# Both norms' reciprocal roots of a step in one GpSimd power operation, with shifts, transposes and row transfers moved to fit

## The chip, the cores and the metric

The kernel runs on one core of one Trainium2 chip. The core has five engines with their own instruction queues: TensorE (PE in the profile, its weight loads PEld), VectorE (DVE), ScalarE (ACT), GpSimd (POOL) and SyncE (SP, which here only issues DMAs). Engines wait for one another through semaphores. The metric is the device time of one execution in microseconds (us), as the median of several runs; lower is better.

## The reference, cut to what matters

64 sequences of 125 tokens with 128 features come out of a strided linear layer; then an attention block with a softplus in place of the softmax, and a mixture of experts, each behind a layer norm with a residual sum:

```python
h = tok(x)                                      # (64, 125, 128)
h = h + attn(layernorm(h))                      # first norm
h = h + ffn(layernorm(h))                       # second norm; 2 shared experts, 8 routed, top 2

def _layernorm(x, axis=-1, eps=1e-05):
    m = jnp.mean(x, axis=axis, keepdims=True)
    v = jnp.var(x, axis=axis, keepdims=True)
    return (x - m) / jnp.sqrt(v + eps)
```

## The kernel before, in words

The kernel has two stages. The first, attention, ends some 226 us into the span. The 64 sequences are worked in 16 groups of four (`GROUP`, `NG`), and each engine runs a software pipeline over steps: the list given to `pipeline` names a function and its lag, and at step i each function handles group i + lag, in the order of the list. Every engine executes its list strictly in that order. The second stage runs the shared and routed experts (pairs of units, PE with DVE and ACT) and ends with the gathered rows being added on DVE (`combine`, L1287).

In a step i of the first stage these things matter here. On DVE: `rope_q(i)` (L1071), `h2_out(i-1)` (L1101, adds the attention output to the residual), `stats2(i-1)` (L1034), `shift1(i+1)` (L1061), `moments2(i-1)` (L1041), `rope_qs(i)` (L1071, L1085), `shift2(i-1)` (L1066), `rope_k(i)` (L1071 twice, L1091), some weight splitting in steps 3 to 7 (`w1_low`, `w2_low`, L1116), `x_split(i-1)` (L1109, L1111), routing of a part in steps 7 to 10, 13 and 14, `weights(i)` (L1096), and `stats1(i+2)`, `moments1(i+2)` for the group two steps ahead. On POOL: `rstd2(i-1)` (L492, L494), from step 9 on scatters of the first part's rows (`scatter_some`, L499: one in step 9, then five a step), and `rstd1(i+2)` (L485, L487). Each `rstd` adds epsilon to the variance and then raises it to the power -0.5, on 125 partitions by 4 columns. On ACT: `ln_out(i+1)` (L831, four activations that apply the first norm with the shift and the root), `x_norm(i-1)` (L839, the same for the second norm), `v_out(i)` (L856), `ln_t_out(i+1)` (L846), the softplus (L819, L823, L825), `h_out(i+2)` (L850), `x_t_out`, `logits_out`, and `w_high` in steps 2 to 6. On PE: `qk_rest(i)` (L605, L606, L608), `v_mm(i)` (L554, L618), `t1(i+1)` (L593, transposes what `ln_out` wrote), `h_first(i+2)` (L554, L566, a quarter of the first layer of a later group), `s_mm(i)` (L627, L631, the scores), `h_rest(i+2)` (L566), `t2`, `lg`, `q_first(i+1)` (L601) and `pv(i)` (L639), whose result `h2_out` of the next step reads.

The first norm's root for group i+1 is thus worked out at the end of step i-1, right behind `moments1`; the second norm's root for group i-1 is worked out in the middle of step i, between `moments2` and `shift2`.

Scatters move 125 rows each to the slots of their experts in DRAM. The first part has 40 of them, the three parts 128. SP loads tiles of the first part once its scatters have landed, PE starts to transpose these tiles (L733) at 287.4 us, and at the end POOL gathers the results with 128 transfers (L508).

Of the kernel before, what the change touches and what calls it, by code (L numbers as in the profile page):

```python
# [5 lines left out]
F32 = mybir.dt.float32  # L6
# [3 lines left out]
ALU = mybir.AluOpType  # L10
# [23 lines left out]
PART_B = [n * GROUP for n in PART_GROUPS]  # L34
# [29 lines left out]
def build(nc, d, out):  # L64
# [4 lines left out]
    with ExitStack() as ctx:  # L69
        def sb(name, shape, dt):  # L70
            return ctx.enter_context(nc.sbuf_tensor(name, shape, dt))
# [4 lines left out]
        def sem(name):  # L76
            return ctx.enter_context(nc.semaphore(name))
# [46 lines left out]
        gatew = sb("gatew", [P, E], F32)  # L124
        b1 = sb("b1", [P, NE * FC], F32)
        b2 = sb("b2", [P, E, D], F32)
        epsc = sb("epsc", [P, 2, GROUP], F32)
        onesf = sb("onesf", [1, T], F32)
        keep = [sb(f"keep{h}", [P, E, n], BF16) for h, n in enumerate(PART_B)]
        zeros = sb("zeros", [P, ZROWS * 2 * D], F16)  # L130
# [27 lines left out]
        bias_rest = work[0:1, 4 * P:4 * P + 4 * D].rearrange("p (r n) -> p r n", r=4)  # L158
        bias_late = work[0:1, 4 * P + 4 * D:4 * P + 8 * D].bitcast(BF16).rearrange("p (k r n) -> p k r n", k=2, r=4)
        st1 = sb("st1", [P, GROUP, 6], F32)  # L160
        mv1 = sb("mv1", [P, GROUP, 2], F32)
        rs1 = sb("rs1", [P, GROUP], F32)
        ve1 = sb("ve1", [P, GROUP], F32)
        sh1 = sb("sh1", [P, GROUP], F32)
        ln = carve(GROUP * D).rearrange("p (b n) -> p b n", b=GROUP)
        ln_t = carve(GT)
# [4 lines left out]
        sp = carve(GT)  # L171
        wei = carve(GT)
        st2 = sb("st2", [P, GROUP, 6], F32)
        mv2 = sb("mv2", [P, GROUP, 2], F32)
        rs2 = sb("rs2", [P, GROUP], F32)
        ve2 = sb("ve2", [P, GROUP], F32)
        sh2 = sb("sh2", [P, GROUP], F32)
        xn = carve(GROUP * D).rearrange("p (b n) -> p b n", b=GROUP)
        xt_all = sb("xt_all", [P, 2, B * T], F16)
# [52 lines left out]
        s_x, s_xa = sem("x_loaded"), sem("x_alternate_loaded")  # L232
        s_h_mm = sem("h_products")
        s_h = sem("h_stored")
        s_st1a, s_st1, s_ve1, s_rs1, s_sh1, s_ln = (sem(n) for n in ("ln1_stats", "ln1_moments", "ln1_var_eps", "ln1_rstd", "ln1_shift", "ln1_done"))
        s_t1, s_lnt = sem("ln1_transposed"), sem("ln1_t_stored")
        s_qk, s_rp, s_rope = sem("qk_products"), sem("rope_parts"), sem("rope_done")
        s_v_mm, s_v = sem("v_products"), sem("v_stored")
        s_s, s_abs, s_exp, s_lnp, s_wei = (sem(n) for n in ("scores", "score_abs", "score_exp", "score_log", "weights_done"))
        s_pv, s_h2 = (sem(n) for n in ("pv_products", "h2_done"))  # L240
        s_st2a, s_st2, s_ve2, s_rs2, s_xn = (sem(n) for n in ("ln2_stats", "ln2_moments", "ln2_var_eps", "ln2_rstd", "ln2_done"))
        s_xhi, s_xlo = (sem(n) for n in ("x_high", "x_low"))
        s_t2, s_xt, s_lg_mm, s_lg = (sem(n) for n in ("x_transposed", "x_t_stored", "gate_products", "logits_stored"))
        s_whi, s_wlo = sem("w_high"), [sem(f"w{n + 1}_low") for n in range(2)]
# [53 lines left out]
        def part_of(g):  # L298
            return sum(g >= n for n in PART_FIRST[1:PARTS])
# [140 lines left out]
        def _(pool):  # L440
            eng = pool
# [37 lines left out]
                    eng.wait_ge(s_sqsum, k - 1)  # L479
                    nc.gpsimd.tensor_tensor(ssq_sum[:], ssq_sum[:], ssq[:, :, k], ALU.add).then_inc(s_sqsum, 1)  # L480

            def rstd1(g):
                done(eng, s_st1, g + 1)
                done(eng, s_ln, g)
                nc.gpsimd.tensor_tensor(ve1[0:T], mv1[0:T, :, 1], epsc[0:T, 0], ALU.add).then_inc(s_ve1, 1)  # L485
                done(eng, s_ve1, g + 1)
                nc.gpsimd.tensor_tensor(rs1[0:T], ve1[0:T], epsc[0:T, 1], ALU.pow).then_inc(s_rs1, 1)  # L487

            def rstd2(g):
                done(eng, s_st2, g + 1)  # L490
                done(eng, s_xn, g)
                nc.gpsimd.tensor_tensor(ve2[0:T], mv2[0:T, :, 1], epsc[0:T, 0], ALU.add).then_inc(s_ve2, 1)  # L492
                done(eng, s_ve2, g + 1)
                nc.gpsimd.tensor_tensor(rs2[0:T], ve2[0:T], epsc[0:T, 1], ALU.pow).then_inc(s_rs2, 1)  # L494
# [18 lines left out]
            def start_scatter(h):  # L513
                eng.wait_ge(s_routed, h + 1)
                eng.wait_ge(s_zero[h], 16 * PART_TILES[h] * TILE // CLEAR)
                eng.wait_ge(s_xlo, PART_FIRST[h + 1])

            first_step = ROUTE_STEP[0] + 2
            per_step = [1] + [5] * (NG - 1 - first_step)

            def scatter_some(i):
                if i == first_step:
                    start_scatter(0)
                before = sum(per_step[:i - first_step])
                for n in range(per_step[i - first_step]):
                    scatter(before + n)

            pipeline([(rstd2, -1), (sum_squares, 0, at(1)), (scatter_some, 0, at(first_step, NG - 1)), (rstd1, 2), (split_biases, 0, at(-1))])
            for n in range(sum(per_step), PART_B[0] * TOP):
                scatter(n)  # L530
            for h in range(1, PARTS):
# [14 lines left out]
        def _(pe):  # L546
            eng = pe
# [433 lines left out]
        def _(dve):  # L981
            eng = dve
# [240 lines left out]
            def routing(i):  # L1223
                for h, step in enumerate(ROUTE_STEP):
# [173 lines left out]
```

## Time and profile before

| | |
|---|---|
| median of 3 runs | 685.07 us (682.99 to 688.38) |
| the profiled execution | 684.17 us, of which the span from first to last instruction is 682.3 us |
| busy in the span | PE 94%, PEld 82%, DVE 84%, ACT 77%, POOL 65% |
| mean granted TensorE clock | 0.979 of full speed |
| chain that ended last | PE 71%, DVE 18%, ACT 4%, issue 3%, DMA 2% |

Busy shares are means over both stages. A row of the timeline gives start and length in us, the engine, the line of the kernel, the operation, the tiles out<-in with shapes, how many instructions are merged in it, and in brackets how long the engine had been idle before and what ended that.

### The profile page before, as it was taken

How to read it: one execution, taken by the hardware profiler on the slowest of the kernel's cores; microseconds unless marked ns; L12 is line 12 of the kernel's file. 1: busy time of each engine (PE TensorE's matmuls, PEld its weight loads, DVE VectorE, ACT ScalarE, POOL GpSimd, SP SyncE). 2: the span in 40 equal slices, each digit the busy share in tenths (PEclk: the TensorE clock that was granted, in tenths of full speed). 3: DMA queues.
4: the chain of work that ended last, by engine and by line, in shares of the span. 5: the costliest groups of instructions: out<-in, count | busy, mean ns of one | idle time of the engine just before them, and what ended most of it. 6: DMA issues, size and time to landing. Idle time of an engine off the chain costs nothing.

```text
span 682.3 us, 20161 instructions
## 1 busy us (share of the span) xinstructions
PE 644.6 (94%) x7198; PEld 561.8 (82%) x7198; DVE 573.6 (84%) x1122; ACT 526.8 (77%) x1055; POOL 445.7 (65%) x349
## 2 busy tenths in 40 slices
PE   6889999899997889999999999999999999999994
PEld 5566767676765779899999999999999989999994
DVE  1468999898697679888888888889999989999996
ACT  1867877556654868988888888888888888888882
POOL 2422121126766668886888885888888888888881
PEclk9979999899998889999999999999999999999998
DMA  9767466232211111134444444444444342222222
GB/s 336 251 175 253 139 219 197 77 95 67 77 26 25 30 48 37 44 95 124 126 129 131 129 131 113 127 125 129 129 127 128 100 110 73 51 66 52 65 51 58
DMA packets 101485, 76.15 MB, mean 112 GB/s; under 512 B 20935, under 2 KB 96651, under 8 KB 101134
## 3 DMA queue, kind: packets, MB, share of 16 engines
q1 hardware_dynamic: 79680, 57.15, 27.8%
q0 software_dynamic: 20544, 16.68, 9.9%
q8 instruction: 62, 1.02, 0.6%
q10 hardware_dynamic: 1166, 1.03, 0.5%
q14 instruction: 33, 0.27, 0.1%
HBM read 39.19 MB, written 35.36 MB: 109 GB/s over the span
## 4 chain that ended last, share of the span: by engine, by line
PE 71%; DVE 18%; ACT 4%; issue 3%; DMA 2%; ACTq 1%; DVEq 0%; POOL 0%
PE y_ps L717 10%; PE y_ps L718 9%; PE y_ps L719 9%; PE pre_ps L704 9%; PE pre_ps L703 9%; PE pre_ps L705 9%; DVE flow L1071 4%; PE y_ps L566 4%; PE xp_ps L733 3%; DVE st L1034 2%; DMA flow<-in_rowb 2%; PE pre_ps L639 2%; PE xp_ps L631 2%; ACT flow L932 2%; DVE flow L1262 2%
## 5 line engine op out<-in xcount | busy, mean ns | idle before, releaser
L932 ACT ACTIVATE flow<-pre_ps,b,down 128x256 f32<-128x256 f32 (+1 forms) x608 | 292.6, 562 | 30.3 <-PE pre_ps L705 11.2
L508 POOL DMA_INDIRECT rows_all<-y_slots,pos x128 | 207.2, 1618 | 42.3 <-issue 38.4
L499 POOL DMA_INDIRECT x_slots<-rows_all,pos x128 | 189.6, 1481 | 54.1 <-issue 42.7
L717 PE MATMUL y_ps<-whi,flow 128*128 (+1 forms) x1216 | 217.2, 222 | 6.4 <-DVE flow L1262 6.3
L718 PE MATMUL y_ps<-wlo,flow 128*128 (+1 forms) x1216 | 215.5, 221 | 0.0
L719 PE MATMUL y_ps<-whi,flow 128*128 (+1 forms) x1216 | 215.5, 221 | 0.0
L1262 DVE SCALAR_TENSOR_TENSOR flow<-flow,up 128x1024 f16<-128x1024 f32 (+1 forms) x152 | 192.4, 1265 | 0.4
L1255 DVE TENSOR_SCALAR flow<-flow,up 128x1024 f16<-128x1024 f32 (+1 forms) x152 | 124.0, 816 | 44.3 <-ACT flow L932 31.8
L717 PEld LDWEIGHTS y_ps<-whi,flow 128*128 128x128 f16 (+1 forms) x1216 | 140.0, 115 | 12.8 <-DVE flow L1262 7.8
L718 PEld LDWEIGHTS y_ps<-wlo,flow 128*128 128x128 f16 (+1 forms) x1216 | 140.2, 115 | 1.0
L719 PEld LDWEIGHTS y_ps<-whi,flow 128*128 128x128 f16 (+1 forms) x1216 | 140.3, 115 | 0.0
L703 PE MATMUL pre_ps<-xr_t,whi 128*128 128x256 f16 x352 | 95.9, 273 | 0.0
L704 PE MATMUL pre_ps<-xr_t,whi 128*128 128x256 f16 x352 | 95.9, 273 | 0.0
L705 PE MATMUL pre_ps<-xr_t,wlo 128*128 128x256 f16 x352 | 95.9, 273 | 0.0
L703 PE MATMUL pre_ps<-xt_all,whi 128*128 128x250 f16 x256 | 69.7, 272 | 0.0
L704 PE MATMUL pre_ps<-xt_all,whi 128*128 128x250 f16 x256 | 69.7, 272 | 0.0
L705 PE MATMUL pre_ps<-xt_all,wlo 128*128 128x250 f16 x256 | 69.5, 271 | 0.0
L946 ACT ACTIVATE xr_t<-xp_ps 128x512 f16<-128x512 f16 x88 | 52.5, 597 | 17.3 <-PE xp_ps L733 16.8
L485 POOL TENSOR_TENSOR ve<-mv,epsc 125x4 f32<-125x4 f32 x16 | 3.2, 201 | 91.5 <-DVE mv L1041 91.3
L831 ACT ACTIVATE flow<-h_all,sh,rs 125x128 f32<-125x128 f32 x64 | 26.3, 482 | 37.3 <-DVE sh L1061 37.3
L1071 DVE SCALAR_TENSOR_TENSOR flow<-pre_ps,colb,rope 128x500 f32<-128x500 f32 x64 | 45.0, 723 | 1.0 <-PE pre_ps L601 0.6
L1034 DVE BATCH_NORM_STATS2 st<-h_all 125x6 f32<-125x128 f32 x128 | 27.9, 280 | 19.9 <-ACT h_all L850 18.3
(177 smaller groups left out, 1115.1 us busy)
## 6 DMA issues: line engine op xcount, KB each, us to landing
x_slots<-zeros SPq DMA_DIRECT2D x44, 256.0 KB, 4.7
xr_in<-x_slots SPq DMA_DIRECT2D x88, 128.0 KB
y_slots<-flow SPq DMA_DIRECT2D x88, 128.0 KB
flow<-in_x SPq DMA_DIRECT2D x8, 750.0 KB, 5.2
h_all<-in_x SPq DMA_DIRECT2D x12, 375.0 KB, 5.0
out<-h_all SPq DMA_DIRECT2D x16, 250.0 KB
rows_all<-in_rw SPq DMA_DIRECT2D x1, 2048.0 KB, 13.2
x_slots<-rows_all,pos POOLq DMA_INDIRECT x128, 3.2
```

Source lines behind the costliest of these rows:

```text
L499: nc.gpsimd.indirect_dma_start(x_slots[h], bass.IndirectOffsetOnAxis(ap=pos[0:T, b, k:k + 1], axis=0), rows_all[0:T, b, :], None).then_inc ...
L508: nc.gpsimd.indirect_dma_start(gat[0:T, g % GBUF, b, k, :], None, y_slots[h], bass.IndirectOffsetOnAxis(ap=pos[0:T, g * GROUP + b, k:k + 1 ...
L703: nc.tensor.matmul(dst, hi, x_hi, start=True, stop=False)
L704: nc.tensor.matmul(dst, hi, x_lo, start=False, stop=False)
L705: last = nc.tensor.matmul(dst, lo, x_hi, start=False, stop=True)
L717: nc.tensor.matmul(dsts[t], h, hi, start=first and f == 0, stop=False)
L718: nc.tensor.matmul(dsts[t], h, lo, start=False, stop=False)
L719: last = nc.tensor.matmul(dsts[t], l, hi, start=False, stop=final and f == FC - 1 and (first or t == 1))
L932: last = nc.scalar.activation(gel[:, par, f * TILE:f * TILE + n], pre_ps[:, par, f // 2, (f % 2) * TILE:(f % 2) * TILE + n], ACT.Gelu, bia ...
L1071: nc.vector.scalar_tensor_tensor(rparts[:, n].rearrange("p (b t) -> p b t", t=T), src[:, 0:GT].rearrange("p (b t) -> p b t", t=T), colb[:, ...
L1255: nc.vector.tensor_scalar(high, g, up[:, 1:2], None, ALU.mult).then_inc(s_hhi, 1)
L1262: nc.vector.scalar_tensor_tensor(low, g, up[:, 1:2], high, ALU.mult, ALU.subtract).then_inc(s_hlo, 1)
```

## The change

The two variances of a step lie side by side in one tensor `mv`, so do roots and sums. One function `rstds(i)` takes the place of `rstd1` and `rstd2`: it waits for the moments of both norms (group i+1 of the first, group i-1 of the second) and issues one addition and one power over 125x8 elements in steps 1 to 14; in steps -1 and 0 (first norm only) and 15 and 16 (second only) it has 125x4. On POOL it stands first in the step, ahead of the squares, the scatters and the splitting of biases. Scatters go from five to six a step. On DVE `shift1` moves from ahead of `moments2` to behind `rope_qs`, right ahead of `shift2`, and both wait for the same semaphore. On PE `h_first` moves ahead of `t1` for the groups from 2 on.

```diff
-            def rstd1(g):
-                done(eng, s_st1, g + 1)
-                done(eng, s_ln, g)
-                nc.gpsimd.tensor_tensor(ve1[0:T], mv1[0:T, :, 1], epsc[0:T, 0], ALU.add).then_inc(s_ve1, 1)
-                done(eng, s_ve1, g + 1)
-                nc.gpsimd.tensor_tensor(rs1[0:T], ve1[0:T], epsc[0:T, 1], ALU.pow).then_inc(s_rs1, 1)
...
+            def rstds(i):
+                if i + 1 < NG:
+                    done(eng, s_st1, i + 2)
+                    done(eng, s_ln, i + 1)
+                if i > 0:
+                    done(eng, s_st2, i)
+                    done(eng, s_xn, i - 1)
+                c = slice(0 if i + 1 < NG else 1, 2 if i > 0 else 1)
+                nc.gpsimd.tensor_tensor(ve[0:T, c], mv[0:T, c, :, 1], epsc[0:T, 0, c], ALU.add).then_inc(s_ve, 1)
+                done(eng, s_ve, i + 2)
+                nc.gpsimd.tensor_tensor(rs[0:T, c], ve[0:T, c], epsc[0:T, 1, c], ALU.pow).then_inc(s_rs, 1)
...
-            per_step = [1] + [5] * (NG - 1 - first_step)
+            per_step = [1] + [6] * (NG - 1 - first_step)
...
-            pipeline([(rstd2, -1), (sum_squares, 0, at(1)), (scatter_some, 0, at(first_step, NG - 1)), (rstd1, 2), (split_biases, 0, at(-1))])
+            pipeline([(rstds, 0, range(-1, NG + 1)), (sum_squares, 0, at(1)), (scatter_some, 0, at(first_step, NG - 1)), (split_biases, 0, at(-1))])
...
-            pipeline([(qk_rest, 0), (ranks_early, 0), (v_mm, 0), (h_first, 2, at(0, 1)), (h_rest, 2, at(0, 1)), (t1, 1), (h_first, 2, at(2, NG - 1)), (s_mm, 0), (h_rest, 2, at(2, NG - 1)), ...
+            pipeline([(qk_rest, 0), (ranks_early, 0), (v_mm, 0), (h_first, 2, at(0, 1)), (h_rest, 2, at(0, 1)), (h_first, 2, at(2, NG - 1)), (t1, 1), (s_mm, 0), (h_rest, 2, at(2, NG - 1)), ...
...
             def shift1(g):
                 done(eng, s_ln, g)
-                done(eng, s_rs1, g + 1)
+                done(eng, s_rs, g + 1)
...
             def shift2(g):
                 done(eng, s_xn, g)
-                done(eng, s_rs2, g + 1)
+                done(eng, s_rs, g + 3)
...
-            pipeline([(fold_out, 0, at(-1)), (rope_q, 0), (h2_out, -1), (stats2, -1), (shift1, 1), (moments2, -1), (rope_qs, 0), (shift2, -1), (rope_k, 0),
+            pipeline([(fold_out, 0, at(-1)), (rope_q, 0), (h2_out, -1), (stats2, -1), (moments2, -1), (rope_qs, 0), (shift1, 1), (shift2, -1), (rope_k, 0),
```

## Rows read from the trace of the kernel before

**Rows 1.** The page: the chain that ended last, share by engine.

```profile
PE 71%; DVE 18%; ACT 4%; issue 3%; DMA 2%; ACTq 1%; DVEq 0%; POOL 0%
```

**Rows 2.** Timeline of one step, 99.8 to 112.1 us, all engines.

```profile
99.82 0.69 DVE L1101 TENSOR_TENSOR h_all<-pre_ps,h_all 125x512 f32<-125x512 f32 x1
...
101.40 0.15 DVE L1061 SCALAR_TENSOR_TENSOR sh<-mv,rs 125x4 f32<-125x4 f32 x1
101.59 0.38 DVE L1041 BATCH_NORM_AGGREGATE mv<-st 125x2 f32<-125x6 f32 x4
101.64 1.65 ACT L831 ACTIVATE flow<-h_all,sh,rs 125x128 f32<-125x128 f32 x4 [1.06 <-DVE sh L1061]
...
102.05 0.20 POOL L492 TENSOR_TENSOR ve<-mv,epsc 125x4 f32<-125x4 f32 x1 [1.79 <-DVE mv L1041]
...
102.32 1.01 POOL L494 TENSOR_TENSOR rs<-ve,epsc 125x4 f32<-125x4 f32 x1
...
103.40 0.45 PEld L593 LDWEIGHTS xp_ps<-ident,flow 125*128 125x128 f32 x4
103.44 0.16 DVE L1066 SCALAR_TENSOR_TENSOR sh<-mv,rs 125x4 f32<-125x4 f32 x1
...
103.70 1.65 ACT L839 ACTIVATE flow<-h_all,sh,rs 125x128 f32<-125x128 f32 x4 [0.41 <-DVE sh L1066]
104.01 0.13 PEld L554 LDWEIGHTS y_ps<-bias,onesh 3*125 3x125 bf16 x1 [0.16 <-issue]
...
105.26 0.57 ACT L856 ACTIVATE flow<-pre_ps 125x512 f32<-125x512 f32 x1
...
105.73 0.13 PEld L627 LDWEIGHTS xp_ps<-maskl 125*125 125x125 bf16 x1 [0.64 <-issue]
...
107.07 0.59 ACT L819 ACTIVATE flow<-xp_ps 125x500 f32<-125x500 f32 x1 [0.77 <-PE xp_ps L631]
...
109.04 0.60 ACT L850 ACTIVATE h_all<-y_ps 125x512 f32<-125x512 f32 x1
...
109.73 0.87 DVE L1034 BATCH_NORM_STATS2 st<-h_all 125x6 f32<-125x128 f32 x4
...
110.71 0.38 DVE L1041 BATCH_NORM_AGGREGATE mv<-st 125x2 f32<-125x6 f32 x4
...
111.14 0.74 DVE L1071 SCALAR_TENSOR_TENSOR flow<-pre_ps,colb,rope 128x500 f32<-128x500 f32 x1
...
112.01 0.69 DVE L1101 TENSOR_TENSOR h_all<-pre_ps,h_all 125x512 f32<-125x512 f32 x1
```

**Rows 3.** Groups by line and shape on POOL: busy us, mean ns, idle before.

```profile
L494 POOL TENSOR_TENSOR rs<-ve,epsc 125x4 f32<-125x4 f32 x16 | 16.4, 1025 | 1.2
```

**Rows 4.** Timeline of step 13, DVE from the split of x to the weights.

```profile
194.79 0.42 DVE L1109 CAST rows_all<-flow 125x512 f16<-125x512 f32 x1
...
198.98 0.68 DVE L1096 SCALAR_TENSOR_TENSOR flow<-xp_ps,flow 125x500 f32<-125x500 f32 x1
```

**Rows 5.** Timeline of steps 0 and 1, POOL and PE.

```profile
22.55 0.20 POOL L485 TENSOR_TENSOR ve<-mv,epsc 125x4 f32<-125x4 f32 x1 [6.13 <-DVE mv L1041]
...
23.81 0.45 POOL L466 TENSOR_TENSOR rowb<-rowb 1x128 f32<-1x128 f32 x1
...
29.86 1.30 POOL L473 DMA_DIRECT2D bias<-work  x2 [0.32 <-POOL work L471]
...
39.47 0.71 PE L593 MATMUL xp_ps<-ident,flow 125*128 125x125 f32 x4 [1.83 <-ACT flow L831]
```

**Rows 6.** Windows: us, busy PE, PEld, DVE, ACT, POOL, then granted clock, DMA.

```profile
40.00:46.00 6.00, 6.00 (x26) 5.38 (x26) 2.71 (x12) 3.26 (x8) 0.00 (x0) 0.50 0.52 98
98.00:110.00 12.00, 11.52 (x84) 8.59 (x83) 11.32 (x31) 9.62 (x19) 2.42 (x4) 1.00 0.59 196
```

**Rows 7.** One line's instructions (L508): ns min/median/max, first and last start.

```profile
L508 POOL DMA_INDIRECT rows_all<-y_slots,pos x128: 1185/1332/2344, 422.1 to 666.7; - x128
```

**Rows 8.** Chain of waits in order of time, its last long piece on DVE.

```profile
674.86 1.66 DVE h_all L1287 x6
```

More of the change, by code:

```diff
@@ L126, in build @@
         b2 = sb("b2", [P, E, D], F32)
-        epsc = sb("epsc", [P, 2, GROUP], F32)
+        epsc = sb("epsc", [P, 2, 2, GROUP], F32)
         onesf = sb("onesf", [1, T], F32)
@@ L160, in build @@
         st1 = sb("st1", [P, GROUP, 6], F32)
-        mv1 = sb("mv1", [P, GROUP, 2], F32)
-        rs1 = sb("rs1", [P, GROUP], F32)
-        ve1 = sb("ve1", [P, GROUP], F32)
+        mv = sb("mv", [P, 2, GROUP, 2], F32)
+        rs = sb("rs", [P, 2, GROUP], F32)
+        ve = sb("ve", [P, 2, GROUP], F32)
+        mv1, mv2, rs1, rs2 = mv[:, 0], mv[:, 1], rs[:, 0], rs[:, 1]
         sh1 = sb("sh1", [P, GROUP], F32)
@@ L173, in build @@
         st2 = sb("st2", [P, GROUP, 6], F32)
-        mv2 = sb("mv2", [P, GROUP, 2], F32)
-        rs2 = sb("rs2", [P, GROUP], F32)
-        ve2 = sb("ve2", [P, GROUP], F32)
         sh2 = sb("sh2", [P, GROUP], F32)
@@ L234, in build @@
         s_h = sem("h_stored")
-        s_st1a, s_st1, s_ve1, s_rs1, s_sh1, s_ln = (sem(n) for n in ("ln1_stats", "ln1_moments", "ln1_var_eps", "ln1_rstd", "ln1_shift", "ln1_done"))
+        s_ve, s_rs = sem("var_eps"), sem("rstd")
+        s_st1a, s_st1, s_sh1, s_ln = (sem(n) for n in ("ln1_stats", "ln1_moments", "ln1_shift", "ln1_done"))
         s_t1, s_lnt = sem("ln1_transposed"), sem("ln1_t_stored")
@@ L240, in build @@
         s_pv, s_h2 = (sem(n) for n in ("pv_products", "h2_done"))
-        s_st2a, s_st2, s_ve2, s_rs2, s_xn = (sem(n) for n in ("ln2_stats", "ln2_moments", "ln2_var_eps", "ln2_rstd", "ln2_done"))
+        s_st2a, s_st2, s_xn = (sem(n) for n in ("ln2_stats", "ln2_moments", "ln2_done"))
         s_xhi, s_xlo = (sem(n) for n in ("x_high", "x_low"))
@@ L480, in sum_squares @@
                     nc.gpsimd.tensor_tensor(ssq_sum[:], ssq_sum[:], ssq[:, :, k], ALU.add).then_inc(s_sqsum, 1)
-            def rstd1(g):
-                done(eng, s_st1, g + 1)
-                done(eng, s_ln, g)
-                nc.gpsimd.tensor_tensor(ve1[0:T], mv1[0:T, :, 1], epsc[0:T, 0], ALU.add).then_inc(s_ve1, 1)
-                done(eng, s_ve1, g + 1)
-                nc.gpsimd.tensor_tensor(rs1[0:T], ve1[0:T], epsc[0:T, 1], ALU.pow).then_inc(s_rs1, 1)
[L489 to L494, printed above, removed]
+            def rstds(i):
[9 more added lines that the diff above has]
+                nc.gpsimd.tensor_tensor(rs[0:T, c], ve[0:T, c], epsc[0:T, 1, c], ALU.pow).then_inc(s_rs, 1)
             def scatter(n):
@@ L524, in scatter_some @@
                 before = sum(per_step[:i - first_step])
-                for n in range(per_step[i - first_step]):
-                    scatter(before + n)
-            pipeline([(rstd2, -1), (sum_squares, 0, at(1)), (scatter_some, 0, at(first_step, NG - 1)), (rstd1, 2), (split_biases, 0, at(-1))])
+                for n in range(before, min(before + per_step[i - first_step], PART_B[0] * TOP)):
+                    scatter(n)
+            pipeline([(rstds, 0, range(-1, NG + 1)), (sum_squares, 0, at(1)), (scatter_some, 0, at(first_step, NG - 1)), (split_biases, 0, at(-1))])
             for n in range(sum(per_step), PART_B[0] * TOP):
@@ L687, in ranks_early @@
                     ranks(ROUTE_STEP.index(i - 2))
-            pipeline([(qk_rest, 0), (ranks_early, 0), (v_mm, 0), (h_first, 2, at(0, 1)), (h_rest, 2, at(0, 1)), (t1, 1), (h_first, 2, at(2, NG - 1)), (s_mm, 0), (h_rest, 2, at(2, NG - 1)), (fold_once, 0, at(-2)), (t2, -1), (lg, -2), (q_first, 1), (pv, 0)],
+            pipeline([(qk_rest, 0), (ranks_early, 0), (v_mm, 0), (h_first, 2, at(0, 1)), (h_rest, 2, at(0, 1)), (h_first, 2, at(2, NG - 1)), (t1, 1), (s_mm, 0), (h_rest, 2, at(2, NG - 1)), (fold_once, 0, at(-2)), (t2, -1), (lg, -2), (q_first, 1), (pv, 0)],
                      last=NG - 1)
```

## The prediction, made before the changed kernel ran

> **What bounds the kernel now.** I read the page first. The chain that ended last is 71% PE and 18% DVE, and POOL has 0% of it [rows 1]. Followed in order of time, the chain is nearly all PE once the experts run; in the first stage it goes round between DVE and PE once a step. So the change, which touches only steps of the first stage and the place of scatters, can gain or lose only there, and I read the timeline of one plain step closely [rows 2]. From one `h2_out` to the next a step lasts 112.01 - 99.82 = 12.19 us. In it the second norm's root is on the path: `moments2` starts at 101.59, POOL's addition at 102.05, the power at 102.32, it ends at 103.33, and `shift2` starts 0.11 later at 103.44; `rope_k` follows and PE's scores start 0.64 late at 105.73 [rows 2]. The first norm's root is not on the path: it is ready since the end of the step before, so `shift1` runs at 101.40 and `ln_out` at 101.64, two us before `shift2` [rows 2]. ACT then has little room: two short waits, 0.41 ahead of `x_norm` and 0.77 ahead of the softplus, and DVE's `stats1` at 109.73 starts right when `h_out` ends (109.04 + 0.60) [rows 2].
>
> **What the change removes.** One addition and one power a step on POOL, 0.20 and 1.01 us [rows 2]. They lay in POOL's idle time and nothing waited for them, so this saves nothing. The sixth scatter a step moves six of the first part's rows ahead. Nothing waits for that either: PE transposes the first routed tile only after the first shared pairs, and the chain shows PE as the bound from there on. At the far end POOL's gathers start from 422.1 to 666.7 us and the last additions run on DVE at 674.86 [rows 7, 8]; earlier scatters could start gathers earlier, but what ends last there is PE [rows 1]. I cost both at nothing. If the cover were gone, six scatters would be worth some 6 x 1.9 = 11 us, since the 128 gathers take (666.7 - 422.1)/127 = 1.93 us each [rows 7].
>
> **What it adds: the power over 8 columns.** The trace has the power at one width only, 1.01 us for 4 columns (32 times, mean 1.025) [rows 2, 3]. An addition takes 0.20 for the same 4 columns and 0.45 for 128 on one partition, so its columns cost (0.45 - 0.20)/124, about 2 ns [rows 2, 5]. What the power has on top of the addition, 1.01 - 0.20 = 0.81 us, is either a fixed cost or 0.20 for each column. The bounds for 8 columns are therefore 1.01 (all fixed) and 2.02 (all proportional); between them lies 0.20 + 8 x 0.20 = 1.82, the addition's cost fixed and the rest per column. I take 1.82: both operations pay for dispatch and memory, which the addition's row measures, and what is left is the arithmetic itself, which I would expect to repeat per column. The Trainium skill (GPSIMD Engine Reference, 3.1 Elementwise) describes an operation there as a short dispatch followed by a software loop bounded by the number of elements. By that rule the price is 1.82; if the 0.81 were a fixed cost it would be 1.01, and no row here separates the two.
>
> **What it moves: `shift1` and `ln_out`.** Let p be the power's time. `moments2` doesn't start earlier without `shift1` ahead of it, because it waits for the end of `stats2` (100.61 + 0.87) anyway. The new `shift1` starts where `shift2` did, at 103.44 + (p - 1.01), and `shift2` 0.08 behind it; so DVE's own path grows by 0.1 + (p - 1.01). `ln_out` starts 0.24 behind `shift1`, as now (101.64 - 101.40): at 103.69 instead of 101.64 with p = 1.01. Two paths then go round [rows 2]:
>
> PE's: `ln_out` 1.65, 0.11 to `t1` (103.40 less 103.29), 0.61 until the next weight load (104.01 less 103.40), so the scores start at 103.45 + 0.24 + 1.65 + 0.11 + 0.61 = 106.06 instead of 105.73: +0.33. `h_first` in front of `t1` fills the wait but doesn't shorten this.
>
> ACT's and DVE's: from `shift1`, 0.24; `ln_out` and `x_norm` 1.56 each (103.70 to 105.26); from `v_out` to the end of `h_out` 4.38 less the wait of 0.77, 3.61; 0.09 to `stats1`; 0.98 to `moments1`; 0.38 + 0.74 through `rope_q` to `h2_out`; then 2.23 to the addition, 0.27 to the power, p, and 0.11. That is 11.77 + p, less about 0.16 where neighbours overlap, 12.62 with p = 1.01: +0.43. So the slack that `ln_out` lived on is spent, and the step is late even if the wider power costs nothing.
>
> Step by step, with p = 1.01: eight plain steps (3 to 6, 8, 10 to 12) at 0.43 make 3.4. In steps 9 and 13 DVE works without a gap from `x_split` to `weights` (step 13: 194.79 to 198.98 [rows 4]), and `x_split` needs `x_norm`, whose end moves from 103.70 + 1.65 = 105.35 to 103.69 + 1.56 + 1.65 = 106.90, so by 1.55: these two make 3.1. Steps 2, 7 and 14 are held by DVE's scales, by routing, or by PE at a lower clock; I give them 0.3 each (0 to 0.43), 0.9. Step 15 has only the second norm and stays. Together 7.4.
>
> Step 1 is the one that can gain: PE idles 1.83 before `t1` [rows 5], and `h_first` now fills this. Against that, `ln_out` there starts some 0.4 later, and the splitting of biases now stands ahead of the second group's root: 23.81 to 31.16, 7.35 us, into an idle time of 6.13 [rows 5], so that root is 1.2 late, most of it hidden by ACT's waits. I put the net at -1.0 with p = 1.01, and at -0.2 with 1.82.
>
> **The sum.** p = 1.82 adds 0.81 in 13 steps (2 to 14), 10.5. So 7.4 + 10.5 - 0.2 = 17.7 us. With p = 1.01 it is 7.4 - 1.0 = 6.4, with p = 2.02 it is 7.4 + 13.1 = 20.5. On the profiled execution's 684.17 us this gives 701.9, 690.6 and 704.7. That execution is 0.9 below the median of 685.07, well inside the runs' spread of 5.4, so I make no correction.
>
> **The rivals.**
>
> *The power's cost is mostly fixed.* Then 690.6, as worked out. For it: an addition hardly grows with its columns, 2 ns each, so POOL can work through columns fast. Against: 0.81 us is long for a start-up that the addition doesn't have.
>
> *TensorE's clock falls.* In step 1 PE idled 1.83 before `t1` [rows 5], and from 40 to 46 us the granted clock is 0.50, the 1.2 GHz level; in the plain step, with PE busy 11.52 of 12.00, it stays at 1.00, the 2.4 GHz level [rows 6]. With p = 1.82, `h_first` (1.27 of work) begins behind `v_mm` at 103.5 and ends at about 104.75, and `t1` can't start before 104.26 + 2.0 = 106.3: a wait of about 1.55 in each step, nearer to the 1.83 that went before a fall than to the half us that didn't. Six us at half level cost 3.0 of work [rows 6]. Falls in 5 of the 13 steps give 15 us more, 717; with p = 1.01 the wait is 0.75 and I expect none. The Trainium skill (TensorE: Matmul & The Clock Gate, Part 1) says that the throttled state is the default and activity lifts it; the two windows agree with that, and the sum doesn't need it.
>
> *Not slower: the gain in step 1 decides.* If the stretch at half clock after 40 us goes because `h_first` fills PE's wait, that gives 3.0 [rows 6] and the filled wait up to 1.8 [rows 5], 4.8 together. With a fixed power cost and ACT making up its delay in each step, the result would be about 680. It decides only if the 13 later steps lose less than 4.8/13 = 0.37 each; PE's path alone loses 0.33 even with p = 1.01, so it needs everything to go well.
>
> *The six scatters pay.* If gathers rather than PE set the end, up to 11 us come back. Against it: the chain has no POOL [rows 1], and the last gather starts 8 us before the last additions [rows 7, 8]. I fold this into the case above.
>
> **How the numbers follow.** Power per column without falling clock: 0.40, 702. Power mostly fixed: 0.31, 691. Falling clock: 0.23, 712 to 730. Not slower: 0.06, about 680. The prediction is the likeliest, 702. The range goes from 688 (the fixed case less 3 us, the spread of medians) to 716: it leaves out the last case, some of the fixed one and about half of the falling clock, together 0.2. The likeliest case's own range is 698 to 706. One per cent is about what a measurement of this kernel can tell, 6.9 us. The fixed case lies on that bound and goes by about half to either side: faster 0.05, same 0.20, slower 0.75.
>
> **What would show each step right or wrong.** The group of the power at 125x8 (14 times) shows p: near 1.8, or near 1.0. `shift1` should wait for POOL's power in each step by about p - 1.01. `ln_out` should start about 2 us later against `h2_out`, the plain step should last 13.4 (12.6 if p is small), and steps 9 and 13 more. The windows should show the granted clock at 1.00 in plain steps; 0.50 there would be the second rival. From the experts' first pair on, the two traces should have the same length. The prediction is wrong if the plain step stays at 12.2, which would mean that ACT's delay does not come back to `h2_out`, or if the second stage changes.

## The result, and the profile after

| | before | after |
|---|---|---|
| median of 4 runs each | 684.36 us (682.99 to 688.38) | 708.04 us (703.16 to 709.49) |
| ratio after to before, 95% interval | | 1.0329 [1.0286, 1.0372] |
| the profiled execution, its span | 684.17 us, 682.3 us | 706.78 us, 705.0 us |
| from step 16's `h2_out` to the end of the span | 456.1 us | 454.9 us |

The kernel became 3.3% slower. The forecast was 702 us, the range 688 to 716. All of the loss lies in the first stage: from step 16's `h2_out` on, the two traces differ by 1.1 us only.

The chain that ended last, on the page of the changed kernel, answers to [rows 1]:

```profile
PE 63%; DVE 15%; ACT 9%; issue 4%; POOL 4%; DMA 2%; ACTq 1%; DVEq 0%; POOLq 0%
```

POOL now has 4% and ACT 9%, where they had 0% and 4%; PE lost 8 points. The joined root now lies on this chain. The view of waits says between whom (its columns: engine and line that waited, for whom; us in total, times, longest):

```profile
ACT flow L828 <- DVE sh L1058: 78.5, 16, 8.1
...
PE xp_ps L590 <- ACT flow L828: 25.4, 15, 3.1
...
DVE sh L1058 <- POOL rs L491: 13.6, 15, 1.2
...
DVE rows_all L1106 <- ACT flow L836: 10.7, 8, 2.2
```

It is read from below: `shift1` waits for the power (13.6), `ln_out` for `shift1` (78.5, much of it ACT's idle time), `t1` for `ln_out` (25.4), and `x_split` for `x_norm` (10.7). POOL's group of the joined power gives the price, where [rows 3] had 4 columns at 1025 ns:

```profile
L491 POOL TENSOR_TENSOR rs<-ve,epsc 125x8 f32<-125x8 f32 x14 | 23.1, 1648 | 1.1
```

Here is a plain step at full clock, step 5, in the timeline of the changed kernel, beside [rows 2]:

```profile
91.11 0.68 DVE L1098 TENSOR_TENSOR h_all<-pre_ps,h_all 125x512 f32<-125x512 f32 x1
...
93.48 0.20 POOL L489 TENSOR_TENSOR ve<-mv,epsc 125x8 f32<-125x8 f32 x1 [11.24 <-DVE mv L1038]
...
93.76 1.64 POOL L491 TENSOR_TENSOR rs<-ve,epsc 125x8 f32<-125x8 f32 x1
...
95.51 0.16 DVE L1058 SCALAR_TENSOR_TENSOR sh<-mv,rs 125x4 f32<-125x4 f32 x1 [0.85 <-POOL rs L491]
95.62 0.16 DVE L1063 SCALAR_TENSOR_TENSOR sh<-mv,rs 125x4 f32<-125x4 f32 x1
...
95.77 1.65 ACT L828 ACTIVATE flow<-h_all,sh,rs 125x128 f32<-125x128 f32 x4 [3.62 <-DVE sh L1058]
...
97.56 0.62 PE L590 MATMUL xp_ps<-ident,flow 125*128 125x125 f32 x4 [1.43 <-ACT flow L828]
...
97.91 0.14 PEld L624 LDWEIGHTS xp_ps<-maskl 125*125 125x125 bf16 x1
...
104.27 0.68 DVE L1098 TENSOR_TENSOR h_all<-pre_ps,h_all 125x512 f32<-125x512 f32 x1
```

From one `h2_out` to the next it is 104.27 - 91.11 = 13.16 us, 0.97 more than before. `shift1` waits 0.85 for the power, `ln_out` starts 4.66 after `h2_out` where it started 1.82 after it [rows 2], and PE idles 1.43 ahead of `t1`. The scores' weights start 97.91 - 91.11 = 6.80 behind `h2_out` where they started 5.91 behind it, 0.89 later.

The chain that ended last, followed in order of time through this step, does not run over the scores. It goes from the power over `shift1`, `ln_out`, `x_norm` and the rest of ACT's list to the softplus, then over DVE's `weights` and `stats1` to `h2_out`. Three of its longest pieces:

```profile
93.76 1.65 POOL rs L491
96.17 1.25 ACT flow L828 x3
102.39 0.87 DVE st L1031 x4
```

From `shift1` to the next `h2_out` this takes 104.27 - 95.51 = 8.76 us, a number that comes back below.

In other steps more is lost. The windows of the changed kernel (us, each engine's busy time and count, granted clock, DMA share, GB/s), answering to [rows 6]:

```profile
40.00:46.00 6.00, 4.14 (x32) 3.41 (x31) 4.53 (x16) 4.96 (x12) 2.34 (x5) 1.00 0.08 25
92.00:107.00 15.00, 13.57 (x89) 9.40 (x87) 13.11 (x39) 9.63 (x19) 2.11 (x4) 1.00 0.64 216
112.00:115.00 3.00, 3.00 (x19) 3.00 (x18) 2.46 (x4) 2.20 (x5) 0.00 (x0) 0.63 0.02 5
142.00:145.00 3.00, 3.00 (x15) 2.91 (x14) 1.98 (x5) 2.27 (x6) 0.00 (x0) 0.51 0.00 0
...
142.00:150.00 8.00, 8.00 (x61) 7.21 (x60) 5.69 (x18) 5.26 (x11) 0.00 (x0) 0.81 0.22 65
...
199.00:203.00 4.00, 3.56 (x17) 3.51 (x18) 1.85 (x3) 3.26 (x8) 3.35 (x3) 0.57 0.21 50
232.00:236.00 4.00, 3.87 (x23) 2.90 (x24) 2.46 (x6) 2.59 (x5) 3.39 (x3) 0.50 0.19 49
```

The half-clock stretch of step 1 (40 to 46 us) is gone, step 5 is at full clock, and in steps 6, 8, 12 and 14 there are stretches at 0.50 to 0.63, most of their time at the 1.2 GHz level; step 10 has one too (0.79 over 172 to 180 us). Steps 6, 8, 10, 12 and 14 last 14.8 us, where step 5 lasts 13.2. The kernel before has slower stretches too, partly in other steps: over a whole step it was granted 0.93 in step 7, 0.95 in step 8, 0.86 in step 14 and 0.78 in step 15, where the changed kernel has 1.00, 0.88, 0.77 and 0.86. The timeline's `t1` rows of steps 1, 6, 7 and 8, the first of which answers to [rows 5]:

```profile
43.77 0.62 PE L590 MATMUL xp_ps<-ident,flow 125*128 125x125 f32 x4 [1.78 <-ACT flow L828]
...
110.72 0.98 PE L590 MATMUL xp_ps<-ident,flow 125*128 125x125 f32 x4 [1.43 <-ACT flow L828]
...
125.87 0.62 PE L590 MATMUL xp_ps<-ident,flow 125*128 125x125 f32 x4 [1.78 <-ACT flow L828]
...
141.41 0.95 PE L590 MATMUL xp_ps<-ident,flow 125*128 125x125 f32 x4 [1.84 <-ACT flow L828]
```

A `t1` of 0.95 or 0.98 instead of 0.62 runs mostly at the lower level. PE had been idle for 1.43 ahead of it in step 6, and just as long in step 5, where the clock stayed; 1.78 in steps 1 and 7 brought no fall either.

In step 13, as in step 9, DVE shows the other predicted loss, answering to [rows 4]:

```profile
216.13 0.43 DVE L1106 CAST rows_all<-flow 125x512 f16<-125x512 f32 x1 [1.19 <-ACT flow L836]
...
220.36 0.68 DVE L1093 SCALAR_TENSOR_TENSOR flow<-xp_ps,flow 125x500 f32<-125x500 f32 x1
```

`x_split` waits 1.19 for `x_norm`, and the 4.2 us of DVE work to `weights` follow without a gap, as before. At the far end, answering to [rows 7, 8]:

```profile
L505 POOL DMA_INDIRECT rows_all<-y_slots,pos x128: 1182/1328/2350, 434.0 to 676.1; - x128
```

In this view of one line (shortest, median and longest duration in ns, then the first and the last start) a gather takes (676.1 - 434.0)/127 = 1.91 us, and the last one starts 9.4 us later than before. The row of `combine`, in the timelines of before and after, is the last one on DVE:

```profile
674.60 2.70 DVE L1287 SCALAR_TENSOR_TENSOR h_all<-rows_all,gatev,h_all 125x128 f32<-125x128 f32 x10
```

```profile
697.07 2.70 DVE L1284 SCALAR_TENSOR_TENSOR h_all<-rows_all,gatev,h_all 125x128 f32<-125x128 f32 x10
```

It starts 22.5 us later than before, so the end moved by what the first stage lost and not with the gathers.

### The profile page after: what moved, and what is told of

Read it like the earlier page. It is cut to its first block, busy times and chain, and to the rows that moved or that the text cites. A ratio compares the mean times of both kernels' runs of the same rounds, so it can differ in the third digit from the quotient of the medians.

```text
span 705.0 us, 20133 instructions
## 1 busy us (share of the span) xinstructions
PE 648.1 (92%) x7198; PEld 565.0 (80%) x7198; DVE 574.4 (81%) x1122; ACT 522.9 (74%) x1055; POOL 428.8 (61%) x321
## 3 DMA queue, kind: packets, MB, share of 16 engines
q8 instruction: 62, 1.02, 0.6%
## 4 chain that ended last, share of the span: by engine, by line
PE 63%; DVE 15%; ACT 9%; issue 4%; POOL 4%; DMA 2%; ACTq 1%; DVEq 0%; POOLq 0%
PE y_ps L714 9%; PE y_ps L716 9%; PE y_ps L715 9%; PE pre_ps L700 8%; PE pre_ps L701 8%; PE pre_ps L702 8%; POOL rs L491 3%; DVE st L1031 3%; PE xp_ps L730 3%; ACT flow L828 2%; DMA flow<-in_rowb 2%; ACT flow L836 2%; ACT flow L929 2%; DVE h_all L1098 2%; DVE flow L1259 2%
## 5 line engine op out<-in xcount | busy, mean ns | idle before, releaser
L505 POOL DMA_INDIRECT rows_all<-y_slots,pos x128 | 204.7, 1599 | 42.0 <-issue 41.7
L496 POOL DMA_INDIRECT x_slots<-rows_all,pos x128 | 184.2, 1439 | 56.2 <-issue 43.4
L489 POOL TENSOR_TENSOR ve<-mv,epsc 125x8 f32<-125x8 f32 (+1 forms) x18 | 3.6, 200 | 147.5 <-DVE mv L1038 147.5
L828 ACT ACTIVATE flow<-h_all,sh,rs 125x128 f32<-125x128 f32 x64 | 26.4, 482 | 78.5 <-DVE sh L1058 78.5
```

The lines of the kernel that those rows point to most:

```text
L496: nc.gpsimd.indirect_dma_start(x_slots[h], bass.IndirectOffsetOnAxis(ap=pos[0:T, b, k:k + 1], axis=0), rows_all[0:T, b, :], None).then_inc ...
L505: nc.gpsimd.indirect_dma_start(gat[0:T, g % GBUF, b, k, :], None, y_slots[h], bass.IndirectOffsetOnAxis(ap=pos[0:T, g * GROUP + b, k:k + 1 ...
```

## The experiments

All step lengths are from one `h2_out` to the next in the profiled executions, in us:

| step | before | after | wide power | late swap | tied | swap | after, filled |
|---|---|---|---|---|---|---|---|
| 1 | 15.83 | 12.95 | 14.22 | 12.06 | 12.30 | 11.80 | 12.96 |
| 5 | 12.20 | 13.16 | 12.83 | 12.22 | 12.40 | 12.19 | 13.16 |
| 6 | 12.19 | 14.79 | 12.82 | 12.22 | 12.39 | 12.19 | 13.16 |
| 8 | 12.29 | 14.78 | 12.81 | 12.35 | 12.52 | 12.23 | 13.27 |
| 9 | 12.87 | 15.12 | 13.49 | 14.25 | 14.35 | 12.87 | 15.11 |
| 12 | 12.20 | 14.84 | 12.82 | 12.21 | 12.39 | 12.20 | 13.21 |
| 13 | 12.38 | 15.06 | 13.01 | 14.04 | 14.26 | 12.37 | 15.06 |

My theory after the result: three separate losses, namely the power's width on the path of every step, `x_split`'s wait in steps 9 and 13, and a falling clock caused by PE's wait ahead of `t1`. The rivals: that the tie of both shifts to one root costs more than the width; that the clock falls for another reason than that wait; that the scatters matter.

**Wide power alone.** The kernel before, with the second norm's power over 125x8; the four columns more hold ones, and nobody reads their roots.

```diff
...
-        rs2 = sb("rs2", [P, GROUP], F32)
-        ve2 = sb("ve2", [P, GROUP], F32)
+        rs2w = sb("rs2", [P, 2 * GROUP], F32)
+        ve2w = sb("ve2", [P, 2 * GROUP], F32)
+        rs2, ve2 = rs2w[:, 0:GROUP], ve2w[:, 0:GROUP]
...
-                nc.gpsimd.tensor_tensor(rs2[0:T], ve2[0:T], epsc[0:T, 1], ALU.pow).then_inc(s_rs2, 1)
+                nc.gpsimd.tensor_tensor(rs2w[0:T], ve2w[0:T], epsc[0:T, 1], ALU.pow).then_inc(s_rs2, 1)
```

> The kernel before, with one edit: the second norm's power works on 125x8 instead of 125x4 (the four added columns are a constant and nobody reads them). The first norm's root stays early and narrow, shift1 and the transposes stay in place. My theory has the power's width as one of three separate costs: the changed kernel's trace has 1.65 us for 8 columns against 1.01 for 4, so shift2 should start 0.64 later in each of some 13 steps and the time should be 684 + 8 = 692 to 693. If the wider power were only a small part of the loss and ln_out's new place the real one, it would be under 687. If the stall on the power by itself makes TensorE's clock fall, as in the changed kernel, it would be above 698.

Measured: 695.23 us against 685.03, ratio 1.0167 [1.0109, 1.0224], above the 692 to 693 of my theory and under the rival's 698. The group of the power and one step of the timeline:

```profile
L496 POOL TENSOR_TENSOR rs<-ve,epsc 125x8 f32<-125x8 f32 x16 | 26.4, 1653 | 1.3
```

```profile
91.73 0.69 DVE L1103 TENSOR_TENSOR h_all<-pre_ps,h_all 125x512 f32<-125x512 f32 x1
...
94.24 1.64 POOL L496 TENSOR_TENSOR rs<-ve,epsc 125x8 f32<-125x8 f32 x1
...
95.99 0.16 DVE L1068 SCALAR_TENSOR_TENSOR sh<-mv,rs 125x4 f32<-125x4 f32 x1 [0.70 <-POOL rs L496]
...
104.56 0.69 DVE L1103 TENSOR_TENSOR h_all<-pre_ps,h_all 125x512 f32<-125x512 f32 x1
```

`shift2` waits 0.70 and the step lasts 12.83, 0.63 longer: the power's 0.64 more comes back to `h2_out` whole. Steps 2 to 15 together grew by 7.5 us. So width alone is worth 0.63 a plain step. What lies above the expectation is, in the profiled execution, a first `h2_out` at 38.21 us, where before had 34.37 (more on this start below).

All of the width is paid because nothing was to spare. In the step of [rows 2], `rope_qs`, which stands ahead of `shift2` on DVE, has this row:

```profile
102.69 0.68 DVE L1085 TENSOR_TENSOR flow<-flow 128x500 f32<-128x500 f32 x1
```

It ends at 103.37 and the narrow power at 103.33, so the power had 0.04 us of slack. That also fits a chain that showed POOL at 0% before [rows 1]: it went over `rope_qs`.

**Order alone: `h_first` ahead of `t1` in the kernel before.**

```diff
-            ... (t1, 1), (h_first, 2, at(2, NG - 1)), (s_mm, 0), ...
+            ... (h_first, 2, at(2, NG - 1)), (t1, 1), (s_mm, 0), ...
```

> The kernel before, with one edit: on PE h_first stands ahead of t1 for groups 2 and up. My theory: in plain steps ln_out is early, t1 follows h_first without a wait and the scores still wait for DVE, so 12.2 us a step as before; in step 1 h_first fills PE's wait of 1.83 and the stretch at half clock from 40 to 46 us goes, as it did in the changed kernel, where this step took 12.95 instead of 15.83. So 681 to 682, 2 to 3 us faster. Rival: the transposes now come later and hold ln_t_out and the softplus, so a plain step gets slower by 0.1 to 0.3 and the time is 685 to 688.

Measured: 682.27 us, ratio 0.9963 [0.9934, 0.9992]. This is just above the 681 to 682 that were expected. The order on PE costs nothing in a plain step (12.19) and takes 4.0 us off step 1.

**Late shift and order, narrow powers.** `shift1` behind `rope_qs`, `h_first` ahead of `t1`, both powers left at 4 columns, and `shift1` waiting for its own root only.

```diff
-            ... (stats2, -1), (shift1, 1), (moments2, -1), (rope_qs, 0), (shift2, -1), ...
+            ... (stats2, -1), (moments2, -1), (rope_qs, 0), (shift1, 1), (shift2, -1), ...
...
-            ... (t1, 1), (h_first, 2, at(2, NG - 1)), (s_mm, 0), ...
+            ... (h_first, 2, at(2, NG - 1)), (t1, 1), (s_mm, 0), ...
```

> The kernel before, with two edits: shift1 behind rope_qs on DVE, and h_first ahead of t1 on PE. The powers stay narrow and apart, the first norm's root stays early, scatters stay at five. This is the changed kernel without its one power operation. Theory: ln_out starts 1.8 later than before and the slack it lived on is spent, so plain steps go from 12.2 to about 12.6, steps 9 and 13 lose 1.5, and step 1 gains up to 2.9: 684 + 7.4 - 2.9 = 688 to 690. The PE wait ahead of t1 is 0.75, so no fall of the clock in plain steps. If ln_out's place costs nothing, it is 682; if it alone were enough for the falls, 700 and more.

Measured: 687.93 us, ratio 1.0043 [1.0008, 1.0077], the low end of what was expected. Steps 9 and 13 came out at 14.25 and 14.04, 1.38 and 1.66 longer, near the 1.5 of the theory (step 9 at a granted clock of 0.95). But the plain step stayed at 12.2, where the theory had 12.6, though `ln_out` starts late as in the changed kernel. Step 6's rows:

```profile
96.50 0.68 DVE L1101 TENSOR_TENSOR h_all<-pre_ps,h_all 125x512 f32<-125x512 f32 x1
...
99.97 0.16 DVE L1061 SCALAR_TENSOR_TENSOR sh<-mv,rs 125x4 f32<-125x4 f32 x1
...
100.22 1.65 ACT L831 ACTIVATE flow<-h_all,sh,rs 125x128 f32<-125x128 f32 x4 [2.68 <-DVE sh L1061]
...
102.01 0.62 PE L593 MATMUL xp_ps<-ident,flow 125*128 125x125 f32 x4 [0.49 <-ACT flow L831]
...
108.72 0.68 DVE L1101 TENSOR_TENSOR h_all<-pre_ps,h_all 125x512 f32<-125x512 f32 x1
```

`ln_out` starts 3.72 behind `h2_out`, 1.90 later than before, PE waits only 0.49 for it, because `h_first` lies in front, and the step still lasts 108.72 - 96.50 = 12.22. In a plain step the lateness alone is hidden, and the rows show by how little. From `shift1` to the next `h2_out` the kernel before took 112.01 - 101.40 = 10.61 us [rows 2]; here it is 108.72 - 99.97 = 8.75, as in the changed kernel. So there were some 1.85 us to spare, and `shift1` starts 1.89 later than before (3.47 behind `h2_out` where it was 1.58). All that makes it still later is paid in full.

Two of the eight steps that the prediction called plain did grow: step 4 by 0.38, where `moments2` waits 0.47 for `stats2`, and step 10 by 0.52, at a granted clock of 0.92.

**The tie added.** The same, and `shift1` waits for the second norm's root too.

```diff
                 done(eng, s_rs1, g + 1)
+                done(eng, s_rs2, g - 1)
```

> The kernel with shift1 late and h_first ahead of t1 (687.9 in its run, narrow powers apart), with one wait more: shift1 also waits for the second norm's root of this step, as the changed kernel makes it. Both powers stay at 4 columns. This is the changed kernel's order with a power of 1.01. Theory: shift1 moves from the end of L1085 to the end of the power plus 0.11, some 0.3 later, and PE's path carries that: plain steps go from 12.2 to 12.5, steps 7 to 14 alike, so 691 to 693. With it the parts add up: 0.3 for the tie and 0.6 for the width make the 0.96 by which the changed kernel's plain steps are longer. If the tie costs nothing, 688; if it brings the falls of the clock, 698 and more.

Measured: 688.93 us, ratio 1.007 [1.004, 1.01]. This is under the 691 to 693 that were expected and near the 688 of the case in which the tie costs nothing. The median is 1.0 us above the kernel without the tie, where the expectations were 3 apart, and the intervals overlap. The profiled executions differ in the clock as well: the tied one has 1.00 in steps 1 to 15, the one without the tie is below it in steps 7 to 10, 14 and 15. So the tie is read from plain steps. Step 6:

```profile
97.79 0.68 DVE L1102 TENSOR_TENSOR h_all<-pre_ps,h_all 125x512 f32<-125x512 f32 x1
...
100.00 0.20 POOL L492 TENSOR_TENSOR ve<-mv,epsc 125x4 f32<-125x4 f32 x1 [1.39 <-DVE mv L1041]
...
101.42 0.16 DVE L1062 SCALAR_TENSOR_TENSOR sh<-mv,rs 125x4 f32<-125x4 f32 x1
...
110.18 0.68 DVE L1102 TENSOR_TENSOR h_all<-pre_ps,h_all 125x512 f32<-125x512 f32 x1
```

The step lasts 12.39, 0.2 longer than before, where 0.3 was expected. From `shift1` to the next `h2_out` it is 8.76 once more. So in a plain step the three kernels differ only in how long behind `h2_out` their `shift1` starts: 3.47 with the late place, 3.63 with the tie, 4.40 in the changed kernel. The tie is worth 0.16. Of the last 0.77 the power's width is 0.63. Most of the rest is that the joined addition starts later, 93.48 - 91.11 = 2.37 behind `h2_out` where the tied kernel has 2.21; it starts 0.23 behind the end of `moments2` instead of 0.08. It waits for four semaphores where the narrow one waits for two; that this takes the 0.15 is likely but not tested by a run of its own.

**The clock: PE's wait filled.** The changed kernel, with eight transposes of the identity ahead of `t1`'s wait, whose result `t1` writes over.

```diff
                 done(eng, s_lnt, g)
+                if g > 1:
+                    for _ in range(FILL):
+                        nc.tensor.transpose(t1_ps[:, 0:T], ident[0:T, :], ident[0:T, 0:T])
                 done(eng, s_ln, g + 1)
```

> The changed kernel, with one addition: ahead of t1's wait for ln_out PE makes 8 transposes of the identity into the bank that t1 overwrites (groups 2 to 15), some 1.0 us of work in a wait of 1.4. Nothing else is changed and no result depends on them. Theory: the falls of TensorE's clock follow from this wait; with PE busy in it the granted clock stays at 1.00 and the steps that take 14.8 now take 13.2 like their neighbours. Seven such steps at 1.65 make 11 us, so 695 to 698 instead of 707. Rival: the falls have another cause, or the 14.8 has, and the added work costs its own time or nothing: 706 to 715.

Measured: 699.86 us against 685.03, ratio 1.022 [1.0164, 1.0276]. Its windows, and the `t1` of steps 6 and 8:

```profile
92.00:216.00 124.00, 114.78 (x827) 86.92 (x826) 98.58 (x292) 73.07 (x152) 44.66 (x42) 1.00 0.34 105
```

```profile
113.81 0.65 PE L594 MATMUL xp_ps<-ident,flow 125*128 125x125 f32 x4 [0.54 <-ACT flow L832]
...
142.86 0.65 PE L594 MATMUL xp_ps<-ident,flow 125*128 125x125 f32 x4 [0.89 <-ACT flow L832]
```

The granted clock is 1.00 through steps 5 to 12, the wait is 0.5 to 0.9, and steps 6, 8, 10, 12 and 14 last 13.16 to 13.35: 1.5 to 1.65 less each, 7.9 together. The fill takes 1.02 us of PE's time in each step and costs nothing: step 5 lasts 13.16 with it and without. The expected 695 to 698 had counted seven such steps; there are five, and 708.0 less 7.9 is 700.1.

So the falls in steps 6, 8, 10 and 12 go away with PE's wait ahead of `t1`. In step 14 the granted clock is still 0.87, after 0.77 without the fill; a wait of 2.14 is left there. The fill both closes a wait and adds work to PE, and this run does not tell one from the other; the next run, which leaves PE's work as it is and makes the wait longer, bears on that. Steps 9 and 13 did not change (15.11, 15.06), so their loss isn't the clock's.

**The clock, the other way: `t1` first again.** The changed kernel with the old order on PE, so that `h_first` no longer fills the wait.

```diff
-            ... (h_first, 2, at(2, NG - 1)), (t1, 1), (s_mm, 0), ...
+            ... (t1, 1), (h_first, 2, at(2, NG - 1)), (s_mm, 0), ...
```

> The changed kernel with one part undone: on PE t1 again stands ahead of h_first. Theory: with ln_out as late as the change makes it, t1 holds h_first (1.1 us of work) behind it, so each plain step grows from 13.2 to about 14.3 and the wait ahead of t1 from 1.4 to about 2.5, and the clock falls at least as often. 715 to 725. So of the change's parts this is the one that repairs something. If PE's order is without weight, it stays at 707.

Measured: 740.48 us against 684.72, ratio 1.083 [1.0769, 1.0891], 15 above the upper end of the expectation. The mean granted clock is 0.941. The wait ahead of `t1` over all steps:

```profile
L590 PE MATMUL xp_ps<-ident,flow x64: 270/415/442, 18.4 to 256.3; 125*128 125x125 f32 x64
its engine sat idle before it (us, times) until:
  ACT flow L828: 40.0, 15
```

The wait is 40.0/15 = 2.7 us a step, where the changed kernel has 25.4/15 = 1.7, and the median `t1` matmul takes 415 ns where the changed kernel has 270, so over half of them run at the lower level. Steps 1 to 14 last 14.4 to 17.4 us. Step 5, at a granted clock of 1.00, lasts 14.35, as the 14.3 of the theory had it; what the theory missed is the number of falls, since 12 of these 14 steps are below 1.00. The move of `h_first` is what kept the change from costing 8%.

**Scatters, and the power's line.** The changed kernel with five scatters a step again; and, in POOL's idle start, powers over 1, 2 and 16 columns of constants that nobody reads.

```diff
...
+            for m, n in enumerate((1, 2, 16)):
+                nc.gpsimd.tensor_tensor(ladder[0:T, 2 + m, 0:n], ladder[0:T, 0, 0:n], ladder[0:T, 1, 0:n], ALU.pow)
...
-            per_step = [1] + [6] * (NG - 1 - first_step)
+            per_step = [1] + [5] * (NG - 1 - first_step)
```

> The changed kernel with five scatters a step in place of six, and with three powers over constants (125x1, 125x2, 125x16) on POOL at the very start, where POOL otherwise waits some 12 us for the first moments; nobody reads their results. Scatters: my theory has them off every path, so the time stays that of the changed kernel, 703 to 709; if the sixth scatter collided with the powers, five would be faster by 3 us or more; if scatters were worth something at the end, five would be slower by up to 11. The power: 1.01 at 4 columns and 1.65 at 8 are 0.16 for each column on top of 0.37. If that is a straight line, 1 column takes 0.53, 2 take 0.69 and 16 take 2.9. If the engine works in blocks of 4 columns or more, 1 and 2 columns take 1.0 as well.

Measured: 706.14 us, ratio 1.0311 [1.0248, 1.0374]. With six it was 708.04 and 1.0329, so the sixth scatter is worth nothing that shows. The groups on POOL:

```profile
L497 POOL TENSOR_TENSOR rs<-ve,epsc 125x8 f32<-125x8 f32 x14 | 23.1, 1648 | 1.1
...
L460 POOL TENSOR_TENSOR ladder<-ladder 125x16 f32<-125x16 f32 x1 | 2.9, 2893 | 0.0
...
L460 POOL TENSOR_TENSOR ladder<-ladder 125x2 f32<-125x2 f32 x1 | 0.7, 693 | 0.0
...
L460 POOL TENSOR_TENSOR ladder<-ladder 125x1 f32<-125x1 f32 x1 | 0.6, 581 | 0.1
```

From 8 to 16 columns the power grows by 1.245, 0.156 a column; 0.4 is left at no column. The narrow widths lie on that line within 0.03 us (0.56 and 0.71 by it), as the theory of a straight line had it, and not on steps of four columns. The Trainium skill (GPSIMD Engine Reference, 3.1 Elementwise) describes a dispatch and then a loop bounded by the number of elements. The trace agrees in form. The fixed 0.4 is more than the 0.20 that a whole addition over 4 or 8 columns takes, so it belongs to the power and not to every operation.

**A version that is faster than both.** The kernel before, with `h_first` ahead of `t1`, and transposes of the identity ahead of `pv` in steps 7 and 15 and ahead of the scores in steps 14 and 15, where PE waited. Their results are written over.

```diff
...
+FILL_PV = {7: 14, 15: 8}
+FILL_S = {14: 11, 15: 14}
...
                 done(eng, s_wei, g)
+                for _ in range(FILL_S.get(g, 0)):
+                    nc.tensor.transpose(s_ps[:, 0:T], ident[0:T, :], ident[0:T, 0:T])
...
                 done(eng, s_rp, 4 * (g + 1))
+                for _ in range(FILL_PV.get(g, 0)):
+                    nc.tensor.transpose(pv_ps[:, 0:T], ident[0:T, :], ident[0:T, 0:T])
```

> The kernel before with h_first ahead of t1 (682.3 in its run) and with filling work on PE at the places where its trace still shows a fall of TensorE's clock: transposes of the identity ahead of pv's wait in step 7 (14 of them) and 15 (8), and ahead of the scores' wait in steps 14 (11) and 15 (14), each into a bank that the next product overwrites. Theory: a wait of 1.7 us or more goes before each of these falls; filled, the clock stays up and each of the three stretches gives back 1 to 2 us, so 677 to 680. If filling doesn't hold the clock there, or costs its own time, 682 to 685.

Measured: 679.26 us against 684.72, ratio 0.9926 [0.9896, 0.9955], within the 677 to 680 that were expected. It is 0.7% faster than before, a small gain, but its interval lies below 1. That interval overlaps with the one of the swap alone, so the part of the fills is read from the steps. The mean granted clock of the profiled execution is 0.995, where before had 0.979, and it is 1.00 in steps 1 to 15. Step 7 went from 15.32 to 14.82, step 14 from 12.34 to 11.21, step 15 from 12.44 to 11.51; step 1 has the 11.80 of the swap.

## Why the prediction came close, and where its steps missed

The direction held, and the time fell into the range, 6 us above the 702. But the sum got there with errors of both signs, and that it came so near is in part luck. By the two profiled executions, with the filled kernel to part steps 2 to 15:

| term | predicted | measured |
|---|---|---|
| first `h2_out` (34.37, after 37.52) | 0 | +3.15 |
| step 1 | -0.2 | -2.9 |
| steps 2 to 15 (176.04, filled 191.54) | +17.9 | +15.5 |
| what the fill takes away there (after 199.61) | 0; as a rival 15 | +8.1 |
| from step 16's `h2_out` on | 0 | -1.1 |
| sum | 17.7 | 22.7 |

The third row is not quite free of falls: before has them in steps 7, 8, 14 and 15, the filled kernel in 14 and 15 (0.87 and 0.79).

- **The power's width: right in kind, too large.** p is 1.65, not 1.82. The failed step is "the addition's cost fixed and the rest per column": the power's own fixed part is 0.4, not 0.20, so a column costs 0.156 instead of 0.20, and 13 steps come to 8.3 instead of 10.5. Wide power alone shows that all of it reaches `h2_out`. The rival of a fixed cost is out. One reading ahead of it was off: the narrow power was not on the chain, but 0.04 us from it.
- **The late `ln_out`: the right path, too long.** The path round ACT and DVE was to take 12.62 with p = 1.01; the tied kernel, which has just that, takes 12.40. So 0.2 a plain step instead of 0.43. The stretch from `v_out` to `stats1` was put at 3.61 + 0.09 = 3.70, with ACT's `h_out` at its end; in the tied kernel it is 3.52 (104.78 to 108.30), and `stats1` starts behind DVE's `weights`. With p = 1.65 the path's sum is 13.26, and the changed kernel has 13.16; the joined addition's later start (0.15), which the sum left out, makes up for more than half of the excess. PE's path, put at +0.33, is not the one that the chain takes; that 0.33 and the width's 0.64 also make 0.97 is chance, as the tied kernel's 0.2 shows.
- **Steps 9 and 13: right.** 1.55 each was predicted for lateness; the narrow kernel shows 1.38 and 1.66. With the width they lost 2.25 and 2.68.
- **Step 1: its gain was put too small.** It gained 2.9. The half-clock stretch did go, as the "not slower" rival had it, but I had left that stretch out of the main sum. The swap alone gains 4.0 there. It could not decide the result, since the later steps lost far more than the 0.37 each that this rival allowed.
- **The clock: taken for a rival at 0.23, and it happened, in part.** The rival computed a wait of "about 1.55"; the trace has 1.27 to 1.89 in steps 1 to 13 and 3.09 in step 14. It came to five slow steps, the number that the rival had picked, by luck: nothing in its working gave a five, and step 14 was slow before. Its price was wrong: 1.6 a fall instead of 3.0, because I took the 6 us at half clock of step 1 as the pattern; from 142 to 150 us the clock averages 0.81, which is 8 x 0.19 = 1.5 us of work lost. Both the likeliest case and this rival were thus true at once, with smaller terms; I had treated them as exclusive.
- **Scatters, the removed addition and the second stage: right**, all worth nothing that shows.
- **The first `h2_out`: not foreseen, and not the change as far as the runs show.** It lies at 34.37 us before and 37.52 after, but 37.46 in the swap alone, 34.35 in late swap and 34.47 in the last version, which have the same swap; in the changed kernel with `t1` first it is 34.67. It goes with the granted clock from 20 to 28 us: in the five traces with 1.00 there it lies at 34.35 to 34.73, in the five with 0.57 to 0.79 at 35.62 to 40.72. What sets the clock there in an execution stays open.

## What to carry to other kernels

An operation that is joined from two is priced by its elements as well as by its start: before a root, or any step on POOL, is widened, see how much slack the narrow one has, since beyond that every column is paid in every step. Here it was 0.04 us. A result that was early and is tied to a later one gives its slack away, first where a step has little (here steps 9 and 13). To see what is left of it, take the time from the moved operation to the end of the step: once it stays the same from kernel to kernel, here 8.76 us, all further lateness is paid. Price a new wait on PE twice, for itself and for the clock after it, and look whether work, even useless work, can fill it.

## What was not expected of the hardware

The same wait ahead of `t1`, 1.43 us, preceded a fall of the clock in step 6 and none in step 5, and from step 6 on the falls came in every second step, although waits of 1.78 to 1.85 in steps 1, 2, 4, 7 and 13 brought none. The same kernel with five scatters had one in step 2 as well (0.88). With waits of 0.5 to 0.9 in steps 5 to 12 of the filled kernel there was none; with a mean of 2.7 the median `t1` ran at the lower level. What decides between two such steps stays open. The Trainium skill (TensorE: Matmul & The Clock Gate, Part 1) says that the throttled state is the default and activity lifts it. The filled kernel agrees: with 1.02 us more work on PE in each step the granted clock stays at 1.00 in steps 5 to 12, and 708 us become 700.
